# One transformer block on one core: hardware loops over attention units and expert pairs written out as straight programs

## The chip, the cores and the metric

The kernel runs on one core of a Trainium2 chip, in one launch. Five engines run a program each, and wait for one another by semaphores: PE (matrix products, with its weight loads shown as PEld), DVE (vector), ACT (activations), POOL (general) and SP (here it only issues DMAs). The metric is the device time of the whole launch in microseconds (us), as the median of several runs.

## The reference, cut to what matters

Input `x` has 4 sequences of 1024 tokens and 256 channels.

```python
x = layernorm(x + attention(x))        # 16 heads of 16 channels, rope on q and k, softmax, w_proj
x = layernorm(x + ffn(x))

# ffn: router of 16 experts, the best 2 of each token, and a shared expert
scores = sigmoid(x @ gate_w); selected = top_2(scores + expert_bias)
shared = silu(x @ shared_gate_w) * (x @ shared_up_w) @ shared_down_w
for e in range(16):
    g, u = split(x @ experts_gate_up[e])      # 2 x 128 columns
    routed += comb[:, e:e+1] * (silu(g) * u @ experts_down[e])
```

## The kernel before

Five stages follow one another, each a block in which all engines have their own program: attention (to about 936 us of the span), projection with first norm and router, routing with the shared expert, the experts (1087 to 1240), and the combination with the second norm.

**Attention** works in 16 *units*: 4 sequences times 4 groups of 4 heads. Each unit has 16 steps. In a step PE makes, for each of the 4 heads of the group, a tile of scores (line 329, 128x512 into one of three banks `scores_ps`), for the unit that is on, and a tile for the row maxima of the unit that comes next (line 316, into one of three banks `rowmax_ps`); then the product of the probabilities with the values (line 341). ACT takes each score tile through the exponential (line 459, `probs`), DVE reduces each `rowmax_ps` (line 497). A score tile needs a free bank, that is, an exponential taken three tiles before. Maxima run 12 steps ahead (`LEAD`), so a written program of one unit covers steps 3 to 18: it crosses from unit u into unit u+1.

Beside this, each unit prepares the one after next: PE projects q and k (line 274, twice a unit), ACT copies them to `raw` (line 425), DVE swaps lanes (line 491), POOL applies rope and splits the result into three bf16 parts (lines 581 to 592), SP writes the parts to DRAM (`write_parts`) and, when the scores of unit u are done, loads the stacks `k_st` and `q_st` of unit u+2 from there (`load_stacks`, 12 DMAs, lines 211 and 214). PE first reads a stack at step 4 of the unit before its own. When two halves of a unit are summed, ACT copies them (line 442), PE turns them, DVE normalises.

The order is written by hand, as Python functions that emit a unit into each engine's program. `units` (line 155) calls them: an opening, then a hardware loop (`Fori`) of seven passes over pairs of units, 0 to 13, with a register that holds the pair, and at last units 14 and 15 with plain numbers. In the loop each waited-for semaphore value and each DRAM address that depends on the unit is worked out in registers of that engine. Of seven passes six end in a jump back; its place is the end of an odd unit's program, which is step 3 of the next even unit. `wait_apart` (line 52) puts register values ahead of two waits.

**The experts** have 80 tiles of 128 routed rows, taken as 40 pairs. POOL fetches rows by indirect DMA (its program is straight). For each pair PE turns the rows (line 1139), multiplies with gate and up weights (line 1150), turns the hidden rows (line 1159) and multiplies with the down weights (line 1168); the four run at lags of 0, 1, 2 and 3 pairs. ACT and DVE copy and multiply between them, SP stores the results. Which expert's weights a tile takes is known only at run time: PE loads the offset from `tile_weights` into a register (`value_load`, line 1124, two for each pair) and addresses the weights by it. `starts_of` keeps the registers in `held`, for the gate product at lag 1 and the down product at lag 3; at k == 0 (every 8th pair) `held` is emptied.

```python
if k == 0:
    held.clear()
for t in range(2):
    held.pop(((k - 4) % SLOT, t), None)
```

`in_turn` (line 623) drives the pairs: the first 8 with plain numbers, a hardware loop of four passes of 8 pairs, and the tail.

Of the kernel before, what the change touches and what calls it, by code (L numbers as in the profile page):

```python
# [12 lines left out]
HG = 4  # L13
GROUPS = HEADS // HG
UNITS = B * GROUPS
KT = L // P
HALF = 512
STEPS = KT * (L // HALF)
# [19 lines left out]
PAIRS = ROUTED_TILES // 2  # L38
# [8 lines left out]
BF16 = mybir.dt.bfloat16  # L47
I32 = mybir.dt.int32
U32 = mybir.dt.uint32

def wait_apart(engine, constant, *waits):

    waits = [(semaphore, value if isinstance(value, int) else engine.to_reg(value)) for semaphore, value in waits]
    engine.wait_ge(*constant)
    for semaphore, value in waits:
        engine.wait_ge(semaphore, value)

def attention(nc, x_t, w_units, cos_t, sin_t, eye, parts_dram, attn, load_weights):
# [5 lines left out]
    with ExitStack() as ctx:  # L67
# [6 lines left out]
        def sem(name):  # L74
            return ctx.enter_context(nc.semaphore(name))
# [36 lines left out]
        consts = sem("consts")  # L112
# [7 lines left out]
        raw_copied = sem("raw_copied")  # L120
# [23 lines left out]
        scores_ready = sem("scores_ready")  # L144
# [7 lines left out]
        v_of = attn[:, :].rearrange("p (b u t c) -> p b u t c", b=B, u=GROUPS, t=KT)  # L152
        block = ctx.enter_context(nc.Block())

        def units(engine, emit):
            emit(-1, 1, False, True, True)
            with engine.Fori(0, UNITS // 2 - 1) as pair:
                emit(pair * 2, 0, True, True, True)
                emit(pair * 2 + 1, 1, True, True, True)
            emit(UNITS - 2, 0, True, True, False)  # L160
            emit(UNITS - 1, 1, True, False, False)

        def step_of(u, par, s, this, next_):

# [9 lines left out]
        def pool_halves(v, h, each=1):  # L174

            return each * (h + 1) if isinstance(v, int) and v == 0 else v * (2 * each) + h * each

        @block.sync
        def _(sp):
            def load_w(v):  # L180
                sp.dma_start(w_sb[:, :, :], w_units[v % GROUPS, :, 0:2 * HG * HD].rearrange("(c p) n -> p c n", p=P)).then_inc(w_loaded, 16)

            def load_wv(c):
                sp.dma_start(wv_sb[:, c, :].rearrange("p (u n) -> p u n", u=GROUPS),
                             w_units[:, c * P:(c + 1) * P, 2 * HG * HD:3 * HG * HD].rearrange("u p n -> p u n")).then_inc(wv_loaded, 16)

            def load_early_x(batch):
                p = (batch - 1) % 2
                sp.dma_start(early_x[p], x_t[batch].rearrange("(c p) t -> p c t", p=P)).then_inc(early_loaded[p], 16)

            def load_x(batch):
                sp.dma_start(xt_sb[:, :, :], x_t[batch].rearrange("(c p) t -> p c t", p=P)).then_inc(x_loaded, 16)

            def write_parts(v, h):

                sp.wait_ge(lo_done, pool_halves(v, h))
                write_half(v, h)

            def write_half(v, h):
                for n in range(PARTS):  # L200
                    sp.dma_start(parts_dram[v, 0, n, :, h].rearrange("d h t -> h d t"),
                                 part[n][0:HG * HD, h, :]).then_inc(parts_out[h], 16)
                    sp.dma_start(parts_dram[v, 1, n].rearrange("d a h t -> d (a h t)").rearrange("d (h a t) -> h d a t", a=2, t=HALF)[:, :, h],
                                 part[n][HG * HD:2 * HG * HD, h, :]).then_inc(parts_out[h], 16)

            def load_stacks(v, par):

                for h in range(2):
                    sp.wait_ge(parts_out[h], (v + 1) * (2 * PARTS * 16))
                for slot in range(SLOTS):  # L210
                    sp.dma_start(k_st[par][slot * HD:(slot + 1) * HD, :, :].rearrange("d h t -> d (h t)"),
                                 parts_dram[v, 1, K_SLOT[slot]].rearrange("d a h t -> d (a h t)")).then_inc(k_loaded, 16)
                for slot in range(SLOTS):
                    sp.dma_start(q_st[par][slot * HD:(slot + 1) * HD, :, :, :].rearrange("d a h t -> d (a h t)"),
                                 parts_dram[v, 0, Q_SLOT[slot]].rearrange("d a h t -> d (a h t)")).then_inc(q_loaded, 16)

            def place_negmax(v, par, h):

                sp.wait_ge(negmax_copied, v * 2 + h + 1)
                for r in range(M_ROWS):  # L220
                    sp.dma_start(q_st[par][ROWS + r:ROWS + r + 1, h, :, :].rearrange("o g (q t) -> o (g q) t", t=P),
                                 negmax_t[r * HG * 4:(r + 1) * HG * 4, :]).then_inc(negmax_placed, 16)

            def unit(u, par, this, next_, after):
                if this:
                    place_negmax(u, par, 1)
                if after:
                    write_parts(u + 2, 0)
                    write_parts(u + 2, 1)
                    sp.wait_ge(qk_ready, u * 2 + 6)  # L230
                    load_w(u + 3)
                    if par:
                        if not this:
                            sp.wait_ge(v_ready, CHUNKS)
                        load_x((u + 3) // GROUPS % B)
                        if not this:
                            sp.wait_ge(v_ready, 2 * CHUNKS)
                            load_early_x(3)
                if next_:
                    place_negmax(u + 1, 1 - par, 0)  # L240
                if after:
                    if this:

                        wait_apart(sp, (consts, 3 * 16), (scores_ready, (u + 1) * (HG * STEPS)))
                    load_stacks(u + 2, par)

            sp.dma_start(eye_f[:, :], eye).then_inc(consts, 16)
            load_w(0)
            load_x(0)
            sp.dma_start(cos_sb[:, :], cos_t).then_inc(consts, 16)  # L250
            sp.dma_start(sin_sb[:, :], sin_t).then_inc(consts, 16)
            for c in range(2):
                load_wv(c)
            load_early_x(1)
            load_early_x(2)
            sp.wait_ge(qk_ready, 2)
            load_w(1)
            sp.wait_ge(second_lo, 1)
            write_half(0, 1)
            write_parts(0, 0)  # L260
            load_stacks(0, 0)
            units(sp, unit)
            load_weights(sp)
            sp.wait_ge(w_loaded, (UNITS + 1) * 16)
            sp.wait_ge(x_loaded, (UNITS // 2 + 1) * 16)

        @block.tensor
        def _(pe):
# [144 lines left out]
            project_qk(0, 0, 1)  # L413
            for i in range(BANKS):
                project_v(i)
            units(pe, unit)

        @block.scalar
        def _(act):
# [60 lines left out]
            part_hi(0, 0, first=True)  # L480
            copy_v(1)
            copy_v(2)
            units(act, unit)

        @block.vector
        def _(dve):
            swap_mask = [lane ^ 1 for lane in range(32)]

            def swap(v, h):
                wait_apart(dve, (consts, 3 * 16), (raw_copied, v * 2 + h + 1))  # L490
                nc.vector.stream_shuffle(swapped[:, h, :], raw[:, h, :], swap_mask).then_inc(swap_done, 1)  # L491

            def take_maxima(v, m):
# [76 lines left out]
            dve.wait_ge(second_step, 4)  # L570
            nc.vector.tensor_tensor(part[2][:, 1, :], second_c[:, :], part[1][:, 1, :], ALU.subtract).then_inc(second_lo, 1)
            nc.vector.memset(k_st[1][ROWS:ROWS + M_ROWS, :, :], 1.0).then_inc(ones_set, 1)
            units(dve, unit)

        @block.gpsimd
        def _(pool):
# [40 lines left out]
            rope(0, 0)  # L617
            split(0, 0)
            place_v(0, 0, first=True)
            units(pool, unit)  # L620

def in_turn(engine, n, slots, lag, emit, before=1):

    before = max(before, -(-lag // slots))
    for j in range(before * slots):
        emit(j, j % slots, lambda l, j=j: j >= l)
    with engine.Fori(before, n // slots) as i:  # L630
        for k in range(slots):
            emit(i * slots + k, k, lambda l: True)
    for j in range(n, n + lag):
        emit(j, j % slots, lambda l, j=j: j - l < n)

def norm_router(nc, x, w_proj, gate_w, eye, attn, rows_dram, router, x1, x1_t, x1_stored, load_constants):
# [414 lines left out]
def experts(nc, eye, router, chosen, weights, gains, fetch_ids, tile_weights, rows_dram, out_dram, stored):  # L1052

    SLOT = 8
    DEEP = 4
    with ExitStack() as ctx:
# [42 lines left out]
        @block.sync  # L1099
        def _(sp):  # L1100
            def pair(j, k, exists):
                sp.wait_ge(result_copied, j + 1)
                sp.dma_start(out_dram[bass.ds(j * (2 * P), 2 * P), :].rearrange("(t p) c -> p t c", p=P),
                             result[k % DEEP][:, :].rearrange("p (t c) -> p t c", c=D)).then_inc(stored[k % DEEP], 16)

            sp.dma_start(idn[:, :], eye).then_inc(idn_loaded, 16)
            in_turn(sp, PAIRS, SLOT, 0, pair)

        @block.gpsimd
        def _(pool):  # L1110
# [7 lines left out]
        def _(pe):  # L1118
# [51 lines left out]
                    last.then_inc(down_done, 1)  # L1170

            pe.wait_ge(idn_loaded, 16)
            in_turn(pe, PAIRS, SLOT, 3, pair)

        @block.scalar
        def _(act):
# [11 lines left out]
                        act.wait_ge(stored[r % DEEP], (j - 3 - r) * (16 // DEEP) + r // DEEP * 16)  # L1188
                    nc.scalar.copy(result[r % DEEP][:, :], down_ps[n][:, :]).then_inc(result_copied, 1)

            in_turn(act, PAIRS, SLOT, 3, pair)

        @block.vector
        def _(dve):
# [24 lines left out]
                instruction.then_inc(gains_step, 1)  # L1219
                dve.wait_ge(gains_step, done[0])  # L1220

            in_turn(dve, PAIRS, SLOT, 2, pair)
            scores3 = router[:, :].rearrange("p (t e) -> p t e", e=EXPERTS)
            for k in range(2):
                then(nc.vector.tensor_tensor(product[:, k, :, :], chosen[:, k, :, :], scores3, ALU.mult))
# [237 lines left out]
```

## Time and profile before

| | us |
|---|---|
| Median of 3 runs | 1345.29 (1341.72 to 1347.10) |
| Profiled execution, its own time | 1346.04 |
| Its span, first to last instruction | 1344.1 |
| PE busy | 1120.0 (83%) |
| DVE busy | 915.9 (68%) |
| ACT busy | 675.6 (50%) |
| POOL busy | 419.4 (31%) |
| Mean granted TensorE clock | 0.921 |

The span is what the profiler saw between the first and the last instruction; the profiled execution's own time has some 2 us around it. Busy times count an engine's data work; register, branch, wait and DMA-issuing instructions run on the engine's sequencer and are not counted.
### The profile page before, as it was taken

Reading aid. Unit: us, or ns where it says so; the run is one execution under the profiler, and the core shown is the slowest. Engines: PE = TensorE matmul, PEld = TensorE weight load, DVE = VectorE, ACT = ScalarE, POOL = GpSimd, SP = SyncE. Lnnn points to the kernel's source line nnn. Section 1 sums busy time; section 2 is a strip of 40 time slices with the busy share of each in tenths; the row PEclk is TensorE's granted clock in tenths of the full one; section 3 lists DMA queues with packets and bytes.
Section 4 is the critical chain, followed back from the end, with each engine's and each line's share of the span. In section 5 each row is a group of like instructions: output and inputs, shape, how many; then the busy total and the mean of one; then the engine's idle time right before and its main releaser. Section 6 shows DMA issues by size and latency. Waiting matters only on the chain. (4 is left out here: it accounts for less than half of the span.)

```text
span 1344.1 us, 23015 instructions
## 1 busy us (share of the span) xinstructions
PE 1120.0 (83%) x5810; PEld 496.6 (37%) x5811; DVE 915.9 (68%) x1743; ACT 675.6 (50%) x1291; POOL 419.4 (31%) x391
## 2 busy tenths in 40 slices
PE   6599999998998998999999899997989659997000
PEld 3343322332332332332333233331785448876000
DVE  4388886886886886888788688880558644444343
ACT  2137666675675765766667567776222102222012
POOL 4304124032241340422403224000212345551775
PEclk9699999999998998999999899999898869999555
DMA  4631340432413214035033141306440025554344
GB/s 164 139 48 29 48 108 12 63 80 27 75 37 70 55 32 95 28 47 106 12 63 83 24 75 40 67 1 217 131 126 0 1 69 154 154 146 107 98 140 137
DMA packets 69626, 104.42 MB, mean 78 GB/s; under 512 B 11696, under 2 KB 58416, under 8 KB 66480
## 3 DMA queue, kind: packets, MB, share of 16 engines
q1 hardware_dynamic: 62640, 84.77, 27.4%
q0 software_dynamic: 6912, 18.88, 5.5%
q14 instruction: 55, 0.45, 0.1%
q8 instruction: 19, 0.31, 0.1%
HBM read 71.90 MB, written 31.46 MB: 77 GB/s over the span
## 5 line engine op out<-in xcount | busy, mean ns | idle before, releaser
L497 DVE TENSOR_REDUCE halfmax<-rowmax_ps 128x1 f32<-128x512 f32 x1024 | 635.5, 682 | 163.3 <-PE rowmax_ps L316 162.7
L459 ACT ACTIVATE probs<-scores_ps 128x512 f32<-128x512 f32 x1024 | 531.0, 606 | 262.7 <-PE scores_ps L329 226.5
L316 PE MATMUL rowmax_ps<-k_st,q_st 96*128 96x512 bf16 x1024 | 387.3, 382 | 31.9 <-DMA q_st<-parts_dram 19.5
L329 PE MATMUL scores_ps<-q_st,k_st 98*128 98x512 bf16 x1024 | 387.9, 383 | 29.8 <-ACT probs L459 29.2
L341 PE MATMUL acc_ps<-probs,v_sb 128*32 128x512 f32 x2048 | 277.7, 615 | 0.1
L329 PEld LDWEIGHTS scores_ps<-q_st,k_st 98*128 98x128 bf16 x1024 | 98.6, 97 | 301.6 <-ACT probs L459 197.7
L316 PEld LDWEIGHTS rowmax_ps<-k_st,q_st 96*128 96x128 bf16 x1024 | 99.7, 98 | 157.3 <-DVE halfmax L497 62.0
L581 POOL TENSOR_TENSOR term_c<-raw,cos_sb 128x512 f32<-128x512 f32 x31 | 39.4, 1272 | 328.0 <-DVE swapped L491 328.0
L1114 POOL DMA_INDIRECT rows<-rows_dram,fetch_ids x80 | 75.8, 948 | 74.2 <-PE rows_t_ps L1139 40.6
L1150 PE MATMUL gate_up_ps<-weights,rows_t 128*128 x320 | 79.2, 392 | 4.4 <-issue 4.4
L274 PE MATMUL misc_ps<-xt_sb,w_sb 128*128 128x512 f32 x128 | 71.7, 687 | 9.2 <-DMA xt_sb<-in_x_t 7.4
L599 POOL COPY v_sb<-attn 128x512 f32 (+1 forms) x16 | 9.8, 610 | 210.5 <-PE acc_ps L341 209.6
L341 PEld LDWEIGHTS acc_ps<-probs,v_sb 128*32 128x32 f32 x2048 | 40.5, 108 | 86.2 <-ACT probs L459 78.0
L1281 POOL DMA_INDIRECT routed<-out_dram,slots x64 | 62.5, 976 | 21.3 <-issue 21.3
L1183 ACT ACTIVATE gate<-gate_up_ps 128x256 f32<-128x256 f32 x40 | 15.4, 384 | 102.7 <-PE gate_up_ps L1150 102.7
L1150 PEld LDWEIGHTS gate_up_ps<-weights,rows_t 128*128 128x128 f32 x320 | 59.5, 196 | 13.6 <-issue 6.7
L1206 DVE TENSOR_TENSOR hidden<-gate_up_ps,gate 128x256 f32<-128x256 f32 x40 | 17.0, 424 | 68.3 <-ACT gate L1183 68.3
L1330 ACT ACTIVATE normed<-total_g,shift_g,rstd_g 128x256 f32<-128x256 f32 x32 | 16.6, 588 | 86.0 <-DVE shift_g L1313 86.0
L589 POOL TENSOR_TENSOR rest<-roped,part 128x512 f32<-128x512 f32 x31 | 35.9, 1157 | 67.8 <-ACT part L437 67.8
L274 PEld LDWEIGHTS misc_ps<-xt_sb,w_sb 128*128 128x128 f32 x128 | 24.9, 216 | 58.0 <-issue 54.1
L1168 PE MATMUL down_ps<-weights,hidden_t 128*128 x160 | 41.5, 383 | 2.1 <-DVE hidden_t L1212 1.2
L1200 DVE COPY rows_t<-rows_t_ps 128x512 f32<-128x512 f32 x40 | 27.7, 691 | 22.2 <-PE rows_t_ps L1139 22.2
(147 smaller groups left out, 1000.5 us busy)
## 6 DMA issues: line engine op xcount, KB each, us to landing
parts_dram<-part SPq DMA_DIRECT2D x192, 64.0 KB
k_st<-parts_dram SPq DMA_DIRECT2D x96, 128.0 KB, 4.3
q_st<-parts_dram SPq DMA_DIRECT2D x96, 128.0 KB, 7.6
out_dram<-result SPq DMA_DIRECT2D x40, 256.0 KB, 2.2
xt_sb<-in_x_t SPq DMA_DIRECT2D x9, 1024.0 KB, 5.8
weights<-in_gate_up SPq DMA_DIRECT2D x2, 2048.0 KB, 10.0
x_q<-in_x SPq DMA_DIRECT2D x8, 512.0 KB, 5.0
rows_dram<-x SPq DMA_DIRECT2D x8, 512.0 KB, 3.1
```

The costliest lines, as they stand in the source:

```text
L274: last = nc.tensor.matmul(misc_ps[:, :], w_sb[:, c, 0:2 * HG * HD], xt_sb[:, c, h * HALF:(h + 1) * HALF], start=(c == 0), stop=(c == 1))
L316: nc.tensor.matmul(rowmax_ps[r % BANKS][:, :], q_st[par][0:ROWS, qt // 4, g, qt % 4 * P:(qt % 4 + 1) * P], k_st[par][0:ROWS, g, kh * HALF: ...
L329: nc.tensor.matmul(scores_ps[i % BANKS][:, :], k_st[par][:, g, s % KT * P:(s % KT + 1) * P], q_st[par][:, s // KT, g, :], start=True, stop ...
L341: last = nc.tensor.matmul(acc_ps[g * VW:(g + 1) * VW, :], v_sb[par][:, s % KT, g, :], probs[s % 2][:, g, :], start=(s % KT == 0), stop=(s ...
L459: nc.scalar.activation(probs[vs % 2][:, g, :], scores_ps[(vs * HG + g) % BANKS][:, :], ACT.Exp, scale=SCALE).then_inc(probs_ready, EXP_COUNT)
L497: nc.vector.tensor_reduce(halfmax[:, qt % 4, g, kh:kh + 1], rowmax_ps[r % BANKS][:, :], AX.X, ALU.max, negate=True).then_inc(rowmax_read, 1)
L581: nc.gpsimd.tensor_tensor(term_c[:, :], raw[:, h, :], cos_sb[:, lo:hi], ALU.mult).then_inc(terms_done, 1)
L589: nc.gpsimd.tensor_tensor(rest[:, :], roped[:, h, :], part[0][:, h, :], ALU.subtract).then_inc(mid_done, 1)
L1114: nc.gpsimd.indirect_dma_start(rows[j % (2 * DEEP)][:, :], None, rows_dram, bass.IndirectOffsetOnAxis(fetch_ids[:, j:j + 1], 0)).then_inc( ...
L1150: last = nc.tensor.matmul(gate_up_ps[n][:, t, :], rows_t[n][:, (2 * t + c) * P:(2 * t + c + 1) * P], weights[:, bass.ds(at[t] + c * 2 * F, ...
L1168: last = nc.tensor.matmul(down_ps[n][:, t * D:(t + 1) * D], hidden_t[n][:, t * P:(t + 1) * P], weights[:, bass.ds(at[t] + 4 * F, D)], star ...
L1281: nc.gpsimd.indirect_dma_start(routed[q % DEEP][:, k, t, :], None, out_dram, bass.IndirectOffsetOnAxis(slots[:, at:at + 1], 0)).then_inc(f ...
```

## The change

The two hardware loops go. `units` and `in_turn` call the same functions in a Python loop over all units and all pairs, with plain numbers, so that each engine's program has every unit and pair written out, and waits and addresses are constants. `wait_apart` is replaced by its two waits. The value loads of the experts, `held` and its emptying stay as they were. No instruction on data, no tile and no order of work changes.

```diff
-def wait_apart(engine, constant, *waits):
-    waits = [(semaphore, value if isinstance(value, int) else engine.to_reg(value)) for semaphore, value in waits]
-    engine.wait_ge(*constant)
-    for semaphore, value in waits:
-        engine.wait_ge(semaphore, value)
...
-        def units(engine, emit):
+        def units(emit):
             emit(-1, 1, False, True, True)
-            with engine.Fori(0, UNITS // 2 - 1) as pair:
-                emit(pair * 2, 0, True, True, True)
-                emit(pair * 2 + 1, 1, True, True, True)
-            emit(UNITS - 2, 0, True, True, False)
-            emit(UNITS - 1, 1, True, False, False)
+            for u in range(UNITS):
+                emit(u, u % 2, True, u + 1 < UNITS, u + 2 < UNITS)
...
-                        wait_apart(sp, (consts, 3 * 16), (scores_ready, (u + 1) * (HG * STEPS)))
+                        sp.wait_ge(consts, 3 * 16)
+                        sp.wait_ge(scores_ready, (u + 1) * (HG * STEPS))
                     load_stacks(u + 2, par)
...
             def swap(v, h):
-                wait_apart(dve, (consts, 3 * 16), (raw_copied, v * 2 + h + 1))
+                dve.wait_ge(consts, 3 * 16)
+                dve.wait_ge(raw_copied, v * 2 + h + 1)
...
-def in_turn(engine, n, slots, lag, emit, before=1):
-    before = max(before, -(-lag // slots))
-    for j in range(before * slots):
-        emit(j, j % slots, lambda l, j=j: j >= l)
-    with engine.Fori(before, n // slots) as i:
-        for k in range(slots):
-            emit(i * slots + k, k, lambda l: True)
-    for j in range(n, n + lag):
-        emit(j, j % slots, lambda l, j=j: j - l < n)
+def in_turn(n, slots, lag, emit):
+
+    for j in range(n + lag):
+        emit(j, j % slots, lambda l, j=j: 0 <= j - l < n)
```

The calls of `units` and `in_turn` lose their engine; SP, PE, ACT, DVE and POOL are changed in attention, SP, PE, ACT and DVE in the experts.

## Rows read from the trace of the kernel before

**Rows 1.** the page, part 2: granted TensorE clock in tenths, 40 slices.

```profile
PEclk9699999999998998999999899999898869999555
```

**Rows 2.** the waits of all engines, whole span: us, times, longest.

```profile
ACT probs L459 <- PE scores_ps L329: 226.5, 210, 3.7
...
ACT probs L459 <- issue: 36.2, 7, 6.0
...
PE rowmax_ps L316 <- DMA q_st<-parts_dram: 19.5, 2, 19.0
```

**Rows 3.** timeline of ACT, one step in units 4 and 5: start, us.

```profile
312.32 1.08 ACT L459 ACTIVATE probs<-scores_ps 128x512 f32<-128x512 f32 x2 [5.92 <-issue]
...
365.00 2.06 ACT L459 ACTIVATE probs<-scores_ps 128x512 f32<-128x512 f32 x4 [1.26 <-PE scores_ps L329]
```

**Rows 4.** the loop's branch line, 300:320: ns min/median/max, starts.

```profile
L157 ACTq COMPARE_BRANCH  x1: 45/45/45, 305.7 to 305.7; - x1
L157 PEldq FUSED_REGOPS  x1: 59/59/59, 305.9 to 305.9; - x1
...
L157 ACTq FUSED_REGOPS  x1: 78/78/78, 312.1 to 312.1; - x1
```

**Rows 5.** timeline of ACT: the copy that opens units 1, 2, 4, 5.

```profile
140.92 0.59 ACT L442 COPY acc_sb<-acc_ps 128x512 f32<-128x512 f32 x1 [0.43 <-PE acc_ps L341]
...
192.36 0.59 ACT L442 COPY acc_sb<-acc_ps 128x512 f32<-128x512 f32 x1 [0.43 <-PE acc_ps L341]
...
301.19 0.59 ACT L442 COPY acc_sb<-acc_ps 128x512 f32<-128x512 f32 x1 [0.43 <-PE acc_ps L341]
...
358.52 0.59 ACT L442 COPY acc_sb<-acc_ps 128x512 f32<-128x512 f32 x1 [0.43 <-PE acc_ps L341]
```

**Rows 6.** the loop's branch line over the whole span.

```profile
L157 ACTq COMPARE_BRANCH  x7: 40/45/45, 196.9 to 851.1; - x7
```

**Rows 7.** windows: stretch, its us, busy us (records), clock, DMA.

```profile
844.00:891.60 47.60, 47.03 (x268) 14.74 (x266) 42.14 (x76) 34.13 (x66) 0.61 (x1) 1.00 0.24 32
...
312.30:316.10 3.80, 3.13 (x11) 0.88 (x12) 1.23 (x4) 2.17 (x4) 0.00 (x0) 0.65 0.02 4
```

**Rows 8.** DMA queues by kind in 88:197, then in 310:400.

```profile
q8 instruction: 6, 0.10, 0.4%
q14 instruction: 9, 0.07, 0.2%
...
q14 instruction: 5, 0.04, 0.2%
```

**Rows 9.** stacks: SP's issue, first `rowmax` on it, landing over the span.

```profile
248.51 2.68 SPq L214 DMA_DIRECT2D q_st<-parts_dram  x6
...
260.73 0.38 PE L316 MATMUL rowmax_ps<-k_st,q_st 96*128 96x512 bf16 x1
...
DMA to landing us min/median/max: 1.6/6.5/9.0
```

**Rows 10.** the chain that ended last, experts: start, us.

```profile
1119.83 1.73 PE gate_up_ps L1150 x8
...
1131.71 1.73 PE gate_up_ps L1150 x8
1134.96 1.73 PE gate_up_ps L1150 x8
...
1215.45 1.73 PE gate_up_ps L1150 x8
```

**Rows 11.** the value loads' line, whole span.

```profile
L1124 PEldq FUSED_REGOPS  x180: 46/151/165, 1094.7 to 1235.1; - x180
L1124 PEldq TENSOR_LOAD <-tile_weights x100: 296/304/660, 1094.1 to 1234.7; - x100
```

**Rows 12.** the experts' branch line, PE.

```profile
L630 PEldq COMPARE_BRANCH  x4: 76/210/215, 1144.9 to 1228.6; - x4
```

More of the change, by code:

```diff
@@ L261, in _ @@
             load_stacks(0, 0)
-            units(sp, unit)
+            units(unit)
             load_weights(sp)
@@ L415, in _ @@
                 project_v(i)
-            units(pe, unit)
+            units(unit)
         @block.scalar
@@ L482, in _ @@
             copy_v(2)
-            units(act, unit)
+            units(unit)
         @block.vector
@@ L572, in _ @@
             nc.vector.memset(k_st[1][ROWS:ROWS + M_ROWS, :, :], 1.0).then_inc(ones_set, 1)
-            units(dve, unit)
+            units(unit)
         @block.gpsimd
@@ L619, in _ @@
             place_v(0, 0, first=True)
-            units(pool, unit)
-def in_turn(engine, n, slots, lag, emit, before=1):
-    before = max(before, -(-lag // slots))
-    for j in range(before * slots):
-        emit(j, j % slots, lambda l, j=j: j >= l)
-    with engine.Fori(before, n // slots) as i:
-        for k in range(slots):
-            emit(i * slots + k, k, lambda l: True)
-    for j in range(n, n + lag):
-        emit(j, j % slots, lambda l, j=j: j - l < n)
+            units(unit)
+def in_turn(n, slots, lag, emit):
+    for j in range(n + lag):
+        emit(j, j % slots, lambda l, j=j: 0 <= j - l < n)
 def norm_router(nc, x, w_proj, gate_w, eye, attn, rows_dram, router, x1, x1_t, x1_stored, load_constants):
@@ L1106, in _ @@
             sp.dma_start(idn[:, :], eye).then_inc(idn_loaded, 16)
-            in_turn(sp, PAIRS, SLOT, 0, pair)
+            in_turn(PAIRS, SLOT, 0, pair)
         @block.gpsimd
@@ L1172, in _ @@
             pe.wait_ge(idn_loaded, 16)
-            in_turn(pe, PAIRS, SLOT, 3, pair)
+            in_turn(PAIRS, SLOT, 3, pair)
         @block.scalar
@@ L1189, in pair @@
                     nc.scalar.copy(result[r % DEEP][:, :], down_ps[n][:, :]).then_inc(result_copied, 1)
-            in_turn(act, PAIRS, SLOT, 3, pair)
+            in_turn(PAIRS, SLOT, 3, pair)
         @block.vector
@@ L1220, in then @@
                 dve.wait_ge(gains_step, done[0])
-            in_turn(dve, PAIRS, SLOT, 2, pair)
+            in_turn(PAIRS, SLOT, 2, pair)
             scores3 = router[:, :].rearrange("p (t e) -> p t e", e=EXPERTS)
```

## Prediction

> **What bounds the kernel now.** I read the page first, then the waits, the timeline of ACT, the branch line, the packets of instructions, and the chain of work. The clock row of the page shows the attention stage (slices 3 to 28) at full clock with dips to 8 [rows 1]. In the windows of the stage PE is busy nearly throughout, 47.03 of 47.60 us in unit 14 [rows 7], so PE sets the pace. The waits agree: ACT spends 226.5 us in 210 short waits on `scores_ps`, at most 3.7 us each. But one row is of another kind: seven waits of `probs` on "issue", 36.2 us together, up to 6.0 us each [rows 2]. There ACT waited for no engine.
>
> The timeline puts a number on one of them. In unit 4 ACT starts an exponential at 312.32 after 5.92 us of idle time, releaser "issue"; at the same step of unit 5 (365.00) it has waited 1.26 us, for PE [rows 3]. The branch line tells why: ACT's sequencer executes the loop's COMPARE_BRANCH at 305.7 in 45 ns, and its next record of that line, the first of the new pass, is at 312.1, 6.3 us later. PE's first record of the new pass is at 305.9 already [rows 4]. PE then has no free bank of `scores_ps` and stops too.
>
> Why ACT alone: the packets of the instruction queues. In the first pass through the loop, with its run-up (88 to 197), q8 carries 6 packets (0.10 MB, 16 KB each) and q14 9 (8 KB each). Within a later pass (310 to 400) q8 has no row at all and q14 has 5 [rows 8]. q8 thus feeds one engine whose body of a pass stays resident, which fits PE; ACT's doesn't stay, and must be read again behind the branch. The Trainium skill ("Advanced Engine Details and Errata", ISA Cache) has the same picture: lines of 16 KB, 32 KB per engine and 128 KB on TensorE. The packets agree for TensorE's line; q14's are half as large. The same page's Control Flow Timing gives 51 ns for a branch and 108 ns for a compare-and-branch; by that rule the removed branches would be worth under 1 us in all. [...]
>
> **Attention, part by part.** The seven passes have six taken back edges, in units 2, 4, ..., 12; ACT's branch starts run from 196.9 to 851.1, so six passes take 654.2 us, 109.0 each [rows 6]. The copy of `acc_sb` that opens a unit stands at 140.92 and 192.36, and at 301.19 and 358.52: 51.44 us for unit 1 without an edge, 57.33 for unit 4 with one [rows 5]. With 51.45 for all twelve units the six passes would take 617.4: gain 654.2 - 617.4 = **36.8 us**. Of the 6.1 us per edge 5.92 - 1.26 = 4.7 is the hold itself [rows 3] and the rest comes behind it: in the window 312.3 to 316.1 the granted clock is 0.65, that is mostly the 1.2 GHz level, after PE had stood still for over 4 us [rows 7]. Both go together, since without the hold PE doesn't stand.
>
> Straight code removes register work from every wait as well (ALU_OP and FUSED_REGOPS records). I cost this at nothing in attention: it runs on the sequencers beside PE's 51 us of work per unit. Unit 14 is already straight with waits on constants. PE is busy there for all but 0.6 of 47.6 us [rows 7] (it is shorter because it has no projections to make), so register work isn't what PE waits for elsewhere. Bounds: a gain of 0 to 2 us over the stage.
>
> What is late next? The stacks of the next unit. In unit 3 SP issues the q parts at 248.51 within 2.68 us; the slowest landing is 9.0 us after an issue, so the last is there by 251.2 + 9.0 = 260.2 at worst, while PE's first `rowmax` on that stack starts at 260.73 [rows 9]. That is a margin of 0.5 us or somewhat more in units without a back edge, and in the six others the hold has so far added 6. After the change all units have the small one. The odd ones never waited: the only waits of `rowmax` on this DMA are two, 19.0 of their 19.5 us in the opening [rows 2]. So I take 0, with up to 1 us in six units as the upper bound. SP's own waits drop their register moves, which can only help.
>
> The price of straight code is more code. At the first pass's rate (6 packets of q8 in 109 us) PE now fetches some 33 more blocks up to 851, q14 about as many. In the first pass, itself read once in a row, the units show no hold: unit 1 takes its 51.44 [rows 5]. So 0; what it costs if that cover is gone is rival (d).
>
> **Experts.** Here the chain of work shows PE's own matmuls end to end: a pair of tiles from one `gate_up_ps` to the next takes 1134.96 - 1131.71 = 3.25 us. From 1119.83 to 1131.71 three pairs take 11.88 instead of 9.75, and up to 1215.45, 27 pairs, 95.62 instead of 87.75: four disturbances, 7.87 us in all, the first of 2.13 [rows 10]. The first lies at the loop's entry, while the first branch on this line executes at 1144.9 [rows 12]; so the back edge isn't their main cause. The code has another: `held.clear()` at k == 0 throws away the offsets of the weights, so at k = 0 and 1 four value loads are made instead of two. The count agrees: 100 = 2 x 40 + 4 x 5 [rows 11]. That stays in the straight program. What goes is around it: in the loop each load has a second register operation for its address (180 = 100 + 80) of 46 ns, about 0.1 us with its gap by my estimate, on a sequencer that is the bound in just these pairs. Eight loads per disturbance give 0.8 us, branch and loop counter (210 ns and two short records) 0.3 to 0.5, two more register sums 0.2: 1.4 of the 1.97 us each, times four **5.5 us**. Bounds: 0 if the loads alone make the hold, 7.9 if it vanishes. The undisturbed 3.25 is the same before the loop, in straight code, as in it: nothing to gain. ACT, DVE and SP wait for PE in this stage, so their loops are hidden.
>
> Sum against the profiled execution (1346.04, span 1344.1): 1346.0 - 36.8 - 5.5 = 1303.7. The median of before is 0.75 lower, so **1303**.
>
> **Rivals.**
> (a) Experts give nothing: the four holds stay at 2 us because load and check, not the addresses, fill PE's sequencer. For it: at 1.97 us per event the two extra pairs of loads alone are nearly 4 x (0.30 + 0.15 + 0.02 and gaps) = 2 to 2.6. Against: part of that has cover. Time 1308.5.
> (b) Something takes the hold's place in attention: the stacks land behind need. It decides from the small margin on; two engines' fetches in the same 14 us of stack traffic may eat it. If each of 13 units waited 1 us more, 1316. Against: units 1, 3, ..., 13 have just this margin, unit 1 with fetches beside it.
> (c) The change doesn't do what it says: the hold isn't the branch but a fetch that comes anyway, since ACT's code must still be read block by block; the six holds move to other places. Then 1340 to 1345. Against: ACT crosses further blocks inside each body and shows no second wait of this kind.
> (d) Slower: the straight program is bound by its fetches. PE's body was resident; now some 33 blocks are new in attention and 7 in experts. If the next block came only when the last was used up, each would hold PE as the branch held ACT. It decides from 42 / 40 = about 1 us per block; at 3 us it gives 1303 + 120 = 1423, at 6 us more. For it: I have no row of a straight run longer than two units. Against: the first pass is read once in a row, free of such waits. The Trainium skill (same page, ISA Cache: "Only 2 cache lines!") speaks for this rival, since two lines leave little to read ahead into; the trace of the first pass doesn't bear it out.
>
> **How the numbers follow.** Forecast 0.70, (a) 0.14, (b) 0.08, (c) 0.04, (d) 0.04. The forecast's own ends are 1345.3 - 38.8 - 7.9 = 1299 and, with (a) and a little of (b), 1312. The range is 1298 to 1312, which leaves out (c), (d) and most of (b). 0.5% (7 us) is about what can be told from no change; faster by more 0.95 (all but part of c, and d), within 0.01, slower 0.04.
>
> **What would show it.** After: no "issue" wait on `probs` over 1 us; all units 51.3 to 51.6 us, unit for unit; no 0.65 clock between 60 and 890 us; q8 packets all through attention. In experts the four holds still there, of 0.4 to 0.8 us. Wrong would be: waits of `rowmax` on the stacks' DMA, holds of PE every 20 us, or a pair pace other than 3.25.

## The result

The changed kernel takes 1296.94 us (median of 4 runs, 1295.4 to 1298.39) where the kernel before took 1343.51 in the same comparison: a ratio of 0.9651, 95% interval 0.9623 to 0.9679, or about 47 us. A later comparison, five runs, gave 1297.23 and 0.9652 (0.9639 to 0.9666). The prediction was 1303, its range 1298 to 1312: the direction and the main mechanism were right, the time lies below the range.

The profiled execution took 1298.39, its span is 1296.6. The page of after, parts 1 to 3: busy us by engine, granted clock by slice, and the instruction queues.

```profile
PE 1103.0 (85%) x5810; PEld 493.1 (38%) x5810; DVE 913.5 (70%) x1743; ACT 674.9 (52%) x1291; POOL 420.6 (32%) x391
...
PEclk9699999999999999999999999998979879999555
...
q8 instruction: 49, 0.80, 0.3%
q14 instruction: 44, 0.36, 0.1%
```

The clock row has no dip between the opening and the end of attention [rows 1]. q8 went from 19 packets to 49, 0.80 MB: PE now fetches its whole program once. q14, which brings the blocks of ACT, DVE and others, fell from 55 to 44; with ACT alone written out (first experiment) it is 31, so ACT's jumps had brought more blocks than its written-out program needs. PE's busy time is 17 us less although no matmul was taken away, which fits the clock.

The waits of all engines, after:

```profile
ACT probs L448 <- PE scores_ps L318: 221.9, 211, 2.7
...
PE rowmax_ps L305 <- DMA q_st<-parts_dram: 19.2, 1, 19.2
```

There is no row of `probs` on "issue" any more, where it had 36.2 us [rows 2]; the wait on PE is about what it was. `rowmax` waits on the stacks once, in the opening. The copy that opens a unit, in the timeline of ACT (units 1 and 4 lie between these rows):

```profile
140.15 0.59 ACT L431 COPY acc_sb<-acc_ps 128x512 f32<-128x512 f32 x1 [0.44 <-PE acc_ps L330]
...
191.22 0.59 ACT L431 COPY acc_sb<-acc_ps 128x512 f32<-128x512 f32 x1 [0.44 <-PE acc_ps L330]
...
293.35 0.59 ACT L431 COPY acc_sb<-acc_ps 128x512 f32<-128x512 f32 x1 [0.44 <-PE acc_ps L330]
...
344.42 0.59 ACT L431 COPY acc_sb<-acc_ps 128x512 f32<-128x512 f32 x1 [0.44 <-PE acc_ps L330]
```

Both are 51.07 us now, against 51.44 and 57.33 [rows 5]. Measured from the first exponential of a unit to that of the next, units 1 to 13 are all 51.06 to 51.08. At the step where ACT had been held:

```profile
299.87 2.06 ACT L448 ACTIVATE probs<-scores_ps 128x512 f32<-128x512 f32 x4 [1.27 <-PE scores_ps L318]
304.58 1.57 ACT L448 ACTIVATE probs<-scores_ps 128x512 f32<-128x512 f32 x3 [2.64 <-PE scores_ps L318]
```

The window behind it, in the view of windows (window, its length, busy time of PE, PEld, DVE, ACT and POOL, granted clock, DMA share, GB/s):

```profile
304.00:307.80 3.80, 3.80 (x21) 1.25 (x20) 2.69 (x5) 2.92 (x6) 0.00 (x0) 1.00 0.03 6
```

ACT waits 1.27 us for PE in unit 4 as in any unit [rows 3], and the clock of the window is 1.00, not 0.65 [rows 7].

The chain of work, experts, from the same pair as [rows 10] to the same pair:

```profile
1076.26 1.73 PE gate_up_ps L1132 x8
...
1087.02 1.73 PE gate_up_ps L1132 x8
1090.27 1.73 PE gate_up_ps L1132 x8
...
1167.90 1.73 PE gate_up_ps L1132 x8
```

The undisturbed pair is 1090.27 - 1087.02 = 3.25 us as before; 27 pairs take 91.64 us, so the four disturbances are 3.89 us together where they were 7.87; the first is 10.76 - 9.75 = 1.01 where it was 2.13.

Where the 47.5 us between the two spans went:

| Part | before | after | gain | forecast |
|---|---|---|---|---|
| Attention, to the last exponential | 933.2 | 890.3 | 42.9 | 36.8 |
| From there to the first gate and up product | 162.6 | 163.4 | -0.9 | 0 |
| Experts, first to last of these products | 135.4 | 129.8 | 5.5 | 5.5 |
| Rest | 113.0 | 113.0 | 0 | 0 |

The 0.9 us between attention and experts is within scatter: that stage takes 161.0 to 163.7 us in the traces of all kernels here.

### The profile page after: what moved, and what is told of

Read it like the earlier page. It is cut to its first block and busy times, and to the rows that moved or that the text cites. A ratio compares the mean times of both kernels' runs of the same rounds, so it can differ in the third digit from the quotient of the medians.

```text
span 1296.6 us, 18098 instructions
## 1 busy us (share of the span) xinstructions
PE 1103.0 (85%) x5810; PEld 493.1 (38%) x5810; DVE 913.5 (70%) x1743; ACT 674.9 (52%) x1291; POOL 420.6 (32%) x391
## 5 line engine op out<-in xcount | busy, mean ns | idle before, releaser
L330 PE MATMUL acc_ps<-probs,v_sb 128*32 128x512 f32 x2048 | 272.8, 605 | 0.1
L589 POOL COPY v_sb<-attn 128x512 f32<-128x512 f32 x16 | 9.7, 609 | 206.5 <-PE acc_ps L330 206.0
L263 PE MATMUL misc_ps<-xt_sb,w_sb 128*128 128x512 f32 x128 | 66.9, 647 | 9.1 <-DMA xt_sb<-in_x_t 7.2
L263 PEld LDWEIGHTS misc_ps<-xt_sb,w_sb 128*128 128x128 f32 x128 | 22.7, 197 | 51.0 <-issue 47.1
```

Source lines behind the costliest of these rows:

```text
L263: last = nc.tensor.matmul(misc_ps[:, :], w_sb[:, c, 0:2 * HG * HD], xt_sb[:, c, h * HALF:(h + 1) * HALF], start=(c == 0), stop=(c == 1))
L330: last = nc.tensor.matmul(acc_ps[g * VW:(g + 1) * VW, :], v_sb[par][:, s % KT, g, :], probs[s % 2][:, g, :], start=(s % KT == 0), stop=(s ...
```

## The experiments

The theory: an engine whose looped program is too long to stay resident must read it again behind each jump back, and is held for it; ACT's was. The first rival: it is the jump as such, of ACT or of all engines together. For the 6 us more than forecast in attention: register work on some engine, which I had set to nothing. The loops are set per engine, with `each` units in a pass (0: written out); in the kernel before it is 2 on all engines, in the changed kernel, called the straight kernel from here on, 0:

```diff
-        def units(engine, emit):
+        def units(engine, emit, each):
             emit(-1, 1, False, True, True)
-            with engine.Fori(0, UNITS // 2 - 1) as pair:
-                emit(pair * 2, 0, True, True, True)
-                emit(pair * 2 + 1, 1, True, True, True)
-            emit(UNITS - 2, 0, True, True, False)
-            emit(UNITS - 1, 1, True, False, False)
+            looped = (UNITS - 2) // each * each if each else 0
+            if each:
+                with engine.Fori(0, looped // each) as i:
+                    for k in range(each):
+                        emit(i * each + k, k % 2, True, True, True)
+            for u in range(looped, UNITS):
+                emit(u, u % 2, True, u + 1 < UNITS, u + 2 < UNITS)
```

In the variants of the straight kernel `wait_apart` is back too; with plain numbers it makes the same two waits. Units are given from exponential to exponential, and of the profiled execution; in a looped variant a unit "with a jump" has the back edge in its step 3. Every ratio is to the kernel before, which took 1343.5 to 1346.2 us beside them.

**ACT's loop alone written out**, from the kernel before.

```diff
-            units(act, unit, 2)
+            units(act, unit, 0)
```

> The kernel before, with ACT's loop alone written out in attention; all other engines keep their loops in both stages. Theory (the hold is ACT's instructions that must be read again behind its jump back): all six holds go, 1343.5 - 36.8 = 1306.7 us, units without and with a jump of the others alike at 51.3 to 51.5 us, clock at its upper level through attention. Rival (the hold is something of all engines' jumps together, or of the hardware loop as such): at least half of the holds stay, 1325 us or more.

1309.24 us (1307.91 to 1310.74), ratio 0.9731 (0.9712 to 0.9749): 37.0 us less than the 1346.24 beside it. Six of six holds are gone; units 51.28 to 51.8, but for two of 54.5 and 54.2, on both sides of one wait of PE for the small `negmax` DMA:

```profile
498.92 0.60 PE L331 MATMUL scores_ps<-q_st,k_st 98*128 98x512 bf16 x1 [2.95 <-DMA q_st<-negmax_t]
```

With the other four engines still jumping, the hold was ACT's alone. The interval allows 34 to 39 us, and the forecast of this term, 36.8, lies in it; that the median comes within 0.2 us of it is partly luck, since the profiled execution carries that one wait, some 6 us in all, and I don't know how many of the others do. It leaves 10 to 12 us of the change to the other engines' loops and the experts'.

**ACT's loop alone put back**, into the straight kernel.

```diff
-            units(act, unit, 0)
+            units(act, unit, 2)
```

> The straight kernel, with ACT's loop alone put back in attention. Theory: the six holds come back whole, 1297 + 36 = 1333 us, even units 2 to 12 at 57 us. The other part of the gain, 0.3 to 0.4 us per unit that I hadn't forecast: if it is DVE's register work, the units without a jump stay at 51.07; if it is ACT's, they go to 51.3 or more.

1336.68 us (1335.63 to 1337.87), ratio 0.9940 (0.9922 to 0.9957). Units with a jump 56.9 to 58.0, the others 51.10 to 51.11 (the last one 51.25). So the holds come back whole, and ACT's register work costs 0.04 us a unit: it isn't what was missed. They are worth 39.5 us here, more than the 36.8 of the kernel before; there the same units also had DVE's jump, which costs 0.2 us by itself (below), and the hold presumably covered it. The registers' line of this run from 295 to 312 us, the branch and the next record (min/median/max ns, first to last start in us):

```profile
L159 ACTq COMPARE_BRANCH  x1: 45/45/45, 302.8 to 302.8; - x1
L159 ACTq FUSED_REGOPS  x1: 78/78/78, 309.5 to 309.5; - x1
```

**ACT looped over single units**, so that the body is half as long and the jumps twice as many.

```diff
-            units(act, unit, 0)
+            units(act, unit, 1)
```

> The straight kernel, with ACT alone in a loop over single units: 14 passes, 13 jumps back, and a body of half the length (some 210 records instead of 419). Theory 1 (a body that stays resident costs nothing, ACT's pair didn't fit): no hold, next record within 0.5 us of the branch, 1297 us within 2. Theory 2 (each jump back costs ACT 6 us, whatever the body): 13 holds of 6 us, 1297 + 79 = 1376 us. Something between, if a short hold of one block's reading stays.

1298.38 us (1297.30 to 1298.62), ratio 0.9650 (0.9634 to 0.9667), that is the time of the straight kernel. Thirteen jumps, none held. Its branch line over the whole span, and the same in one jump:

```profile
L159 ACTq COMPARE_BRANCH  x14: 40/45/45, 145.5 to 809.9; - x14
...
L159 ACTq COMPARE_BRANCH  x1: 45/45/45, 298.8 to 298.8; - x1
L159 ACTq FUSED_REGOPS  x1: 68/68/68, 299.0 to 299.0; - x1
```

The queue that brings ACT's blocks, and those of other engines, which don't differ between these runs; on the page, in this run:

```profile
q14 instruction: 30, 0.25, 0.1%
```

And in the run with ACT looped over pairs:

```profile
q14 instruction: 68, 0.56, 0.2%
```

The next record comes 0.2 us after the branch instead of 6.6. The loop over pairs brings 68 blocks of q14, the one over single units 30, the straight program 44. A jump as such costs ACT nothing that can be told here; it was the length of the body, 419 records against 211. This is the deciding run between the two explanations, and it suggests that the kernel before could have had its 37 us without a straight program; that kernel, with ACT looped over single units and the others over pairs, wasn't run.

**DVE looped over four units**, all else straight.

```diff
-            units(dve, unit, 0)
+            units(dve, unit, 4)
```

> The straight kernel, with DVE alone in a loop over four units: 3 passes, 2 jumps back, body of some 640 records. In the kernel before DVE's body of two units (321 records) took its jump in 0.24 us. Theory (what doesn't fit is read again, on any engine but PE): DVE's next record comes 5 to 6 us after each of the two branches, PE stops for its maxima, 1297 + 2 x (4 to 6) + 12 x 0.25 for register work = 1308 to 1312 us. Rival (it is a property of ACT): jumps in 0.3 us, 1300 us.

1311.85 us (1310.04 to 1315.44), ratio 0.9749 (0.9732 to 0.9765). The branch line of DVE at the first jump:

```profile
L159 DVEq COMPARE_BRANCH  x1: 63/63/63, 300.4 to 300.4; - x1
L159 DVEq FUSED_REGOPS  x1: 74/74/74, 304.8 to 304.8; - x1
```

The timeline of DVE behind it:

```profile
304.91 1.29 DVE L499 TENSOR_REDUCE halfmax<-rowmax_ps 128x1 f32<-128x512 f32 x2 [4.21 <-issue]
```

4.35 us to the next record, where the body of two units took 0.24. The two units with a jump are 58.4 and 58.0. So DVE has a limit too, between 321 and 637 records; its hold is shorter than ACT's.

**PE looped over pairs, and over four units**, all else straight.

```diff
-            units(pe, unit, 0)
+            units(pe, unit, 2)     # and, in the second run, 4
```

> The straight kernel, with PE alone in its old loop of seven passes in attention. PE has the most register records (some 280 a unit). Theory: its sequencer runs ahead, units stay at 51.07 to 51.10, jumps within 0.1 us, and the number of 16 KB instruction blocks falls from 49 to about 20 without any change of the time: 1297 us. Rival: units of 51.2 or more, 1299 or more.

> The straight kernel, with PE alone in a loop over four units: 3 passes, 2 jumps back, body of some 2700 records where the old one had some 1400. Theory (PE too has a size above which its body doesn't stay; 1400 records of 64 bytes are 90 KB, 2700 are 175 KB): the two jumps hold PE for 4 to 6 us each and then cost some us of clock, 1297 + 12 to 16 = 1309 to 1313 us, and the 16 KB blocks are fetched throughout. Rival (PE's program stays whatever its size, or is read ahead of the jump): 1297 us.

Over pairs 1297.74 us (1296.92 to 1299.65), ratio 0.9653 (0.9637 to 0.9669), units 51.05 to 51.06: PE's register work costs nothing. Over four units 1314.07 us (1311.08 to 1315.30), ratio 0.9763 (0.9744 to 0.9781), the two units with a jump 60.2 and 59.1. The queue of PE's blocks on the page, over pairs:

```profile
q8 instruction: 24, 0.39, 0.1%
```

Over four units:

```profile
q8 instruction: 57, 0.93, 0.3%
```

The branch line of PE over four units, at the first jump:

```profile
L159 PEldq COMPARE_BRANCH  x1: 7146/7146/7146, 297.9 to 297.9; - x1
L159 PEldq FUSED_REGOPS  x1: 59/59/59, 305.1 to 305.1; - x1
```

On PE the wait shows as the branch's own duration, 7.1 us, and not as a gap behind it. Within it (297.9 to 305.1) one packet of q8 arrives:

```profile
q8 instruction: 1, 0.02, 1.5%
```

The hold was longer than the 4 to 6 us that I had expected, and the time lies 1 us above the expected 1309 to 1313. So a limit is no property of ACT: it lies between 1381 and 2759 records on PE, between 211 and 419 on ACT, between 321 and 637 on DVE. The experiments show these bounds, not the limits themselves.

**DVE looped over pairs**, all else straight.

```diff
-            units(dve, unit, 0)
+            units(dve, unit, 2)
```

> The straight kernel, with DVE alone in its old loop of seven passes in attention. Theory of the part that I had costed at nothing: the register operation between reciprocal and product of the normalisation delays the product by 0.11 us, twice per unit, and PE stands behind it: steps 3 and 12 at 4.82 and 3.63 instead of 4.71 and 3.52, units at 51.29 instead of 51.07, 1297 + 14 x 0.22 = 1300 us. Rival (it is spread over all engines' register work): units under 51.15.

1302.20 us (1301.56 to 1303.95), ratio 0.9680 (0.9664 to 0.9696). Units without a jump 51.28 to 51.30, with one 51.47 to 51.53; the copies that open units 3, 4 and 5, the jump in unit 4:

```profile
243.51 0.59 ACT L444 COPY acc_sb<-acc_ps 128x512 f32<-128x512 f32 x1 [0.44 <-PE acc_ps L343]
...
294.80 0.59 ACT L444 COPY acc_sb<-acc_ps 128x512 f32<-128x512 f32 x1 [0.44 <-PE acc_ps L343]
...
346.29 0.59 ACT L444 COPY acc_sb<-acc_ps 128x512 f32<-128x512 f32 x1 [0.44 <-PE acc_ps L343]
```

This is what I had missed: 0.22 us in each looped unit, and 0.2 more in one with DVE's jump. Steps 3 and 12 are the expected ones (4.81 and 3.63), and the 0.2 lies whole in step 3, where DVE's jump and loop counter stand between the product and the next reductions (5.02); that they are its cause wasn't tested by itself. The whole is 4 to 5 us (4.1 over the units of this trace, 5 by the medians), not 3, for I hadn't thought of the jump.

**Which operation.** In DVE's normalisation a reciprocal is followed by a product with it, and PE's next `rowmax` stands behind the reductions after it. First I tried to work out address and wait value ahead of the reciprocal's wait in the program with DVE's loop:

```diff
+                place = v * (KT * HG * HD) + h * (4 * HG * HD)
+                again = n + 1
+                if not isinstance(v, int):
+                    place = dve.snap(place)
+                    again = dve.to_reg(n + 1)
                 dve.wait_ge(out_turned, n + 1)
...
-                dve.wait_ge(recip_done, n + 1)
-                dst = attn[:, bass.ds(v * (KT * HG * HD) + h * (4 * HG * HD), 4 * HG * HD)]
+                dve.wait_ge(recip_done, again)
+                dst = attn[:, bass.ds(place, 4 * HG * HD)]
```

> DVE alone in its old loop, as in the run before last of this kind (1302.2 us), but the address of the product and the value of its wait are worked out in registers ahead of the reciprocal's wait, so that no register operation stands between reciprocal and product. Theory (that operation is the 0.11 us, twice a unit): units without a jump go from 51.29 to 51.07 to 51.12, about 3 us less than with the operation in between, 1299 us; units with a jump keep some 0.2 us. Rival (something else of the looped program delays PE): units stay at 51.29.

1301.25 us (1300.65 to 1301.96), units without a jump 51.28: no change. But the trace shows the register operation in its old place, since the address is still completed where the product is emitted. The run didn't test the theory. The next one put back a register for the value of the wait, in the straight kernel:

```diff
-                dve.wait_ge(recip_done, n + 1)
+                again = dve.to_reg(n + 1)
+                dve.wait_ge(recip_done, again)
```

> The straight kernel with one thing of the looped one put back: the value that DVE's product of the normalisation waits for is moved to a register between reciprocal and product, 32 times in all. (In the run with the early address the program still had its register operation between the two, so that run didn't test the theory.) Theory (a register operation in this place delays the product, and PE behind it): the product starts 0.1 to 0.15 us after the reciprocal instead of 0.034, steps 3 and 12 at 4.8 and 3.6, units at 51.2 to 51.3 instead of 51.07, 1297.2 + 2 to 3.5 us = 1299 to 1301. Rival (the looped program's other register work is the cause): units stay at 51.07 though the product comes later, 1297.

1296.97 us (1296.55 to 1299.42), ratio 0.9650 (0.9632 to 0.9667), units 51.05 to 51.08 but two (51.23 and 51.14): neither the delay nor the cost. The MOVE ran 0.08 us before the reciprocal started. A register operation that waited for nothing ran ahead here; my theory was wrong in this form. Then the address alone:

```diff
+                place = dve.snap(dve.to_reg(v * (KT * HG * HD) + h * (4 * HG * HD)), min_val=0, max_val=(UNITS * KT - 4) * HG * HD)
                 dve.wait_ge(recip_done, n + 1)
-                dst = attn[:, bass.ds(v * (KT * HG * HD) + h * (4 * HG * HD), 4 * HG * HD)]
+                dst = attn[:, bass.ds(place, 4 * HG * HD)]
```

> The straight kernel with the address of DVE's normalisation product in a register, as the looped kernel has it, and nothing else of the loop. A register alone cost nothing in the run before: its operation ran ahead of the reciprocal. Here the address operation comes behind the wait for the reciprocal and carries that wait. Theory: the product starts 0.15 us after the reciprocal instead of 0.034, steps 3 and 12 at 4.81 and 3.63, units at 51.28 to 51.30 instead of 51.07, 14 or 16 x 0.22 = 3 to 3.5 us more, 1300.5 us. Rival (the other register work of DVE's loop is needed for the delay): units at 51.07 to 51.12, 1297.

1300.69 us (1299.25 to 1302.62), ratio 0.9673 (0.9655 to 0.9690), units 51.25 to 51.27 but one. The timeline of DVE in the run with the wait's register:

```profile
277.77 0.25 DVE L514 RECIPROCAL recip<-misc_ps 128x16 f32<-128x16 f32 x1
278.06 0.42 DVE L518 TENSOR_TENSOR attn<-misc_ps,recip 128x256 f32<-128x256 f32 x1
```

The same in this run:

```profile
280.64 0.25 DVE L514 RECIPROCAL recip<-misc_ps 128x16 f32<-128x16 f32 x1
281.03 0.42 DVE L518 TENSOR_TENSOR attn<-misc_ps,recip 128x256 f32 x1
```

And its address line there:

```profile
L518 DVEq FUSED_REGOPS  x1: 46/46/46, 280.9 to 280.9; - x1
```

From the start of the reciprocal to that of the product it is 0.29 us in the one and 0.39 in the other. The address operation stands behind the wait and takes the wait onto itself: it can't run ahead, and the product is issued only after it. One such operation, twice a unit, is 0.19 of the 0.22 us.

**The experts' loops alone written out**, from the kernel before: `in_turn` as in the change, `units` with 2 on all engines.

```diff
-            in_turn(pe, PAIRS, SLOT, 3, pair)
+            in_turn(PAIRS, SLOT, 3, pair)
...
-    with engine.Fori(before, n // slots) as i:
-        for k in range(slots):
-            emit(i * slots + k, k, lambda l: True)
-    for j in range(n, n + lag):
-        emit(j, j % slots, lambda l, j=j: j - l < n)
+    for j in range(n + lag):
+        emit(j, j % slots, lambda l, j=j: 0 <= j - l < n)
```

> The kernel before, with the experts' loops alone written out. Theory: attention as before, unit for unit (51.4 and 57.5 us); experts 4 to 5.5 us shorter, 1338 to 1339.5 us. Rival (experts give nothing): 1343.5.

1338.74 us (1334.22 to 1341.86), ratio 0.9947 (0.9925 to 0.9969) against 1346.24: 7.5 us, by the interval 4 to 10, more than expected but with 5.5 inside it. In its trace the four holds are 3.8 us together, as in the changed kernel, the first seven pairs are 1.5 us shorter than before, and attention has its six holds still.

**The offsets kept**, in the straight kernel, with a repeat of the straight kernel beside it.

```diff
-                if k == 0:
-                    held.clear()
```

> The changed kernel once more, beside the next two on one chip: 1297 us within 1.5, units at 51.07 us, four holds of 0.85 to 1.05 us in the experts.

> The changed kernel without the emptying of the held offsets at every 8th pair (in straight code a register that was loaded for lag 1 is still there at lag 3). 80 value loads instead of 100. Theory (the four remaining holds in the experts, 3.9 us in all, are the doubled loads): every pair at 3.25 us, 3.5 to 4 us less than the kernel beside it, 1293 us. Rival (the holds have another cause, such as the order of the first products): no change.

1293.72 us (1291.90 to 1293.87), ratio 0.9623 (0.9610 to 0.9636), against 1297.23 (1295.41 to 1298.08) of the changed kernel on the same chip: 3.5 us less. The timeline of PE, the gate and up products of the same pair as above and 27 pairs later:

```profile
1074.97 1.89 PE L1130 MATMUL gate_up_ps<-weights,rows_t 128*128 x8
...
1162.72 1.89 PE L1130 MATMUL gate_up_ps<-weights,rows_t 128*128 x8
```

The loads of offsets from `tile_weights` (min/median/max ns):

```profile
L1106 PEldq TENSOR_LOAD <-tile_weights x80: 296/299/585, 1051.0 to 1176.5; - x80
```

1162.72 - 1074.97 = 87.75 us, exactly 27 x 3.25: the holds that were left were the doubled loads. This is the fastest version of the case.

## Why the prediction was right and where it failed

*The hold of ACT and its 36.8 us.* Right in place and cause, and in size within the noise: six holds, ended by writing out ACT alone (37.0 us, 34 to 39), brought back by ACT's loop alone, absent with a body of half the length. The part behind it, PE at the 1.2 GHz level, went with it.

*"I cost this at nothing in attention", bounds 0 to 2 us.* This is the step that failed. Register work on PE costs nothing that shows and on ACT 0.04 us a unit, but on DVE 0.22, and 0.41 in units with a jump: 1302.2 against 1297 us, or 4 to 5 in all where the bound was 2. I had argued that the sequencers run beside PE's 51 us, and from the 0.6 us that PE idles in unit 14. But a busy PE says nothing on what a shorter DVE would let it do: a window in which matmuls count as busy until their modelled end hides a delay of 0.1 us. The rows to read were in the trace of before, the timeline of DVE in unit 1 (looped) and in unit 14 (straight):

```profile
177.84 0.25 DVE L524 RECIPROCAL recip<-misc_ps 128x16 f32<-128x16 f32 x1
178.24 0.42 DVE L527 TENSOR_TENSOR attn<-misc_ps,recip 128x256 f32 x1
...
879.88 0.25 DVE L524 RECIPROCAL recip<-misc_ps 128x16 f32<-128x16 f32 x1
880.16 0.42 DVE L527 TENSOR_TENSOR attn<-misc_ps,recip 128x256 f32<-128x256 f32 x1
```

The product starts 0.40 us after the reciprocal in the one and 0.28 in the other. Twice 0.12 in 14 units would have put some 3 us at the centre of the sum, and above its bound.

*51.45 us as the straight unit.* That was the odd units' time, and they carried DVE's register work too; written out they take 51.07. The even ones carry 0.2 us more with DVE's jump, which no row of before shows apart from ACT's hold. So the units came out below the 51.3 to 51.6 us that the prediction named as its sign.

*Stacks in time.* Right: no wait on them in units 1 to 14. Measured at the semaphore, the straight kernel's stacks land 0.8 to 1.7 us before the first `rowmax` in units 2 to 14. Only unit 15's come too late in some executions, by 0.8 us in the repeat of the straight kernel; the second wait of the kernel before (0.6 us) was there too, and not in the opening. That margin is now what a faster unit would meet next.

*The fetches of straight code.* Right in price (nothing): no hold of any engine in units 1 to 13. The count was off: 30 more blocks of PE and not 40, and on q14 11 fewer and not "about as many" more, for I hadn't subtracted what ACT read again. Rival (d) had no share in it, and the Trainium skill's "Only 2 cache lines!" ("Advanced Engine Details and Errata", ISA Cache) didn't bind a program that is read forwards. By the same section's sizes, 128 KB on TensorE in lines of 16 KB, PE would have eight lines by estimate, so the sentence spoke less for rival (d) than the prediction has it. It is a fair warning for jumps: beyond some length a body had to be read again, on all three engines tried. By that section's 256 instructions in 16 KB its 32 KB would hold 512 by estimate, and ACT's 419 records didn't stay; the measured limit is lower than the size alone.

*Experts 5.5 us.* Right in sum, by luck in its parts. The holds fell from 7.87 to 3.89, that is 4.0 and not 5.5: 1.0 us each went where the sum has 1.4, and 0.97 stayed where the prediction expected 0.4 to 0.8. How the 1.0 divides into addresses, branch and loop counter wasn't tested. The other 1.6 us lie in the first seven pairs, where the clock rose to its upper level 2.9 us after the first product instead of 6.2. Repeats and variants show either (3.7 and 2.4 us for the first two pairs, or 4.4 and 3.1 to 3.3): short with the experts looped as before and ACT written out, long with the experts straight and DVE looped. So this part isn't the change's, and its cause is open. Rival (a) was half right: the doubled loads alone make 3.9 of the 7.9.

*Sum.* Attention 6.1 us more than forecast, 4.5 of them in units 2 to 13, the rest in the opening, units 0, 1 and 14; the stage between, 0.9 less. DVE's loop explains 4 to 5 of the 6.1 and ACT's register work 0.5; what is left is no more than the scatter of the opening (the first exponential starts at 85.3 to 87.9 us in these traces) and of unit 14 (47.1 to 47.9). Of the rivals none came true as a whole, and the range was too narrow because a bound of 2 us stood on an argument and not on a row.

## What to carry to other kernels

In this kernel a jump back held an engine for 4 to 7 us when its body was too long to stay; with a shorter one the next record came within 0.4 us of the branch. Look for "issue" idle time at the pass's period, and for packets of the instruction queues in each pass; then halve the body or write it out, for that engine alone. Loop registers cost nothing here where their operations ran ahead, and their full time where one stood behind a wait that the next instruction needed, as an address worked out between two dependent instructions. When a straight stretch and a looped one of the same work are both in a trace, compare them step by step, down to tenths of a us: the difference times the number of units is the forecast.

## What I had not expected of the hardware

PE's held jump is a branch record of 6.8 to 7.1 us, ACT's and DVE's a gap behind a short one (5.1 to 6.6 and 4.1 to 4.4 us). A register MOVE on DVE executed (277.70) ahead of an earlier instruction that still waited (277.77), and a wait on a register's value was then as cheap as one on a constant (51.07 us a unit); the same MOVE's user, an address operation behind a wait, wasn't (51.26). In the straight kernel PE stayed at the 2.4 GHz level from 47 to 890 us without being lowered, where the kernel before fell behind its holds, as to a mean of 0.65 in 312.3 to 316.1.
